# An attention kernel's first items: who issues the first key stacks, who fills the query buffers, when row sums and large loads come

### Which function is being tuned?

```python
# stage 0 (4 items)
scores = einsum('bhqd,bhkd->bhqk', qh, kh) / sqrt(8)
scores = where(mask == 0, -1e9, scores)
e = exp(scores - max(scores, -1)) * mask
x = layer_norm(x + (e / (sum(e, -1) + 1e-9)) @ vh @ Wo.T + bo) * g + b
# stage 1 (4 items)
h = ln1(x); x = x + softmax(causal(rope(q(h)) @ rope(k(h)).T)) @ v(h) @ sa_wo + sa_bo
# stage 2 (4 items)
h = ln2(x); x = x + softmax(rope(q(h)) @ rope(k(y)).T) @ v(y) @ ca_wo + ca_bo
x = x + gelu(ln3(x) @ fc1_w + fc1_b) @ fc2_w + fc2_b
```

### Which lines change?

ScalarE issues item 0's nine key stacks from its own queue, instead of SyncE behind the query stacks. GpSimd fills the query buffers of items 1 and 2 with memsets, where ScalarE did it with activations; ScalarE still fills the first query buffer and both key buffers. Item 1's parts are subtracted by VectorE instead of GpSimd. The sums of residual and bias row, four in a row on GpSimd at item 0's maxima, are done one at each item's maxima. The large loads (the remaining weights and the rotation table) are issued behind item 2's key stacks instead of behind item 0's maxima.

```diff
--- before.py
+++ after.py
@@ -153,7 +153,7 @@
     ("pool", "pool", "pool", "pool", "pool", "pool", "pool", "pool"),
 )
 
-TURNED_BY_DVE = (0, 2, 4)
+TURNED_BY_DVE = (0, 1, 2, 4)
 
 CUTS = (
     "pool", "pe", "pe", "pool", "pool", "pool", "pool", "pe",
@@ -319,7 +319,8 @@
 
         first_in, tab_in, masks_in, rows_in, rest_in = (sem(f"{n}_in") for n in ("first", "tab", "masks", "rows", "rest"))
         inputs_in, x_in = sems(B, "inputs_in"), sems(B, "x_in")
-        fill_set, kc_set, m_set, qk_set, masks_set = (sem(f"{n}_set") for n in ("fill", "kc", "m", "qk", "masks"))
+        fill_set, kc_set, m_set, masks_set = (sem(f"{n}_set") for n in ("fill", "kc", "m", "masks"))
+        q_filled, k_filled = sems(Q_RING, "q_filled"), sem("k_filled")
         pool_set, idents_set, v_set, e_set = (sem(f"{n}_set") for n in ("pool", "idents", "v", "e"))
         v_full, v_out = sem("v_full"), sem("v_out")
         e_full, e_done = sem("e_full"), sem("e_done")
@@ -397,6 +398,14 @@
 
         block = stack.enter_context(nc.Block())
 
+        def stack_parts(eng, dst, parts, of_query, split_to, count, done, which=range(PARTS)):
+
+            for part in which:
+                eng.wait_ge(split_to, (count - 1) * SPLIT + PART_AT[part])
+                for other in range(PARTS):
+                    c = part * PARTS + other if of_query else other * PARTS + part
+                    eng.dma_start(dst[c:STACK:BLOCKS], parts[:, part, :]).then_inc(done, 16)
+
         def rest_words(stacked):
 
             return stacked[REST_ROW:P].bitcast(F32)
@@ -419,48 +428,40 @@
             inputs(2)
             sp.dma_start(row[:], rows.partition_broadcast(P)).then_inc(rows_in, 16)
 
-            def stack_parts(dst, parts, of_query, split_to, count, done, which=range(PARTS)):
-
-                for part in which:
-                    sp.wait_ge(split_to, (count - 1) * SPLIT + PART_AT[part])
-                    for other in range(PARTS):
-                        c = part * PARTS + other if of_query else other * PARTS + part
-                        sp.dma_start(dst[c:STACK:BLOCKS], parts[:, part, :]).then_inc(done, 16)
-
-
-            sp.wait_ge(kc_set, Q_RING)
-            sp.wait_ge(qk_set, 1)
+            sp.wait_ge(q_filled[0], 1)
 
             for at, (kind, n, k) in enumerate(ORDER):
                 a, b = n // B, n % B
                 if kind == "q_parts":
                     if n < Q_RING:
-                        sp.wait_ge(qk_set, n + 1)
+                        sp.wait_ge(q_filled[n], 1)
                     elif k == 0:
                         sp.wait_ge(pv_done, pv_at(n - Q_RING + 1, 0))
-                    stack_parts(q_st[n % Q_RING], q16[n % RING], True, q_split, n + 1, q_stacked[n % Q_RING],
+                    stack_parts(sp, q_st[n % Q_RING], q16[n % RING], True, q_split, n + 1, q_stacked[n % Q_RING],
                                 PARTS_OF[k])
                     if (n, k) == (1, 1):
                         for later in range(B):
                             residual(later)
-                if kind == "kc_parts":
-
-                    stack_parts(kc_st[n % Q_RING], kc16, False, kc_split, kc_splits(n), kc_stacked[n % Q_RING],
+                if kind == "kc_parts" and n:
+
+                    stack_parts(sp, kc_st[n % Q_RING], kc16, False, kc_split, kc_splits(n), kc_stacked[n % Q_RING],
                                 PARTS_OF[k])
                 if kind == "k_stack":
                     if k_fills(n) == 1:
-                        sp.wait_ge(qk_set, Q_RING + RING)
+                        sp.wait_ge(k_filled, RING)
                     else:
                         sp.wait_ge(pv_done, pv_at(n - RING + 1, 0))
-                    stack_parts(k_st[n % RING], k16, False, k_split, n - SELF * B + 1, k_stacked[n % RING])
+                    stack_parts(sp, k_st[n % RING], k16, False, k_split, n - SELF * B + 1, k_stacked[n % RING])
                 if kind == "turn_max":
                     sp.wait_ge(e_done, E_AT[at] + 1)
                     sp.dma_start(q_st[n % Q_RING][M_ROW:M_ROW + PARTS], m_tr[n % RING][:]).then_inc(m_stacked[n % RING], 16)
                     if n == 0:
 
-                        sp.dma_start(w[:, W_FIRST:N_W], weights[:, W_FIRST:N_W]).then_inc(rest_in, 16)
                         inputs(3)
-                        sp.dma_start(tab[:], rope).then_inc(tab_in, 16)
+                if (kind, n, k) == ("kc_parts", 2, 1):
+
+                    sp.dma_start(w[:, W_FIRST:N_W], weights[:, W_FIRST:N_W]).then_inc(rest_in, 16)
+                    sp.dma_start(tab[:], rope).then_inc(tab_in, 16)
                 if kind == "fc2":
                     sp.wait_ge(v_out, V_AT[at] + 1)
                     sp.dma_start(out[b].rearrange("(t p) d -> p t d", p=P), y[b][:]).then_inc(y_stored, 16)
@@ -489,13 +490,18 @@
                                fill=NEVER, base=0, channel_multiplier=-1).then_inc(idents_set, 1)
             pool.wait_ge(idents_set, 1)
 
+            pool.memset(rest_words(q_flat[1]), 0.0).then_inc(q_filled[1], 1)
+            pool.wait_ge(q_filled[1], 1)
             for ring in v_st:
                 settle(pool.memset(ring[:], 0.0))
-            for v in v_of:
+            for ring, v in enumerate(v_of):
                 settle(pool.memset(v[0:SK, 0, :, VAT + HD:VAT + HD + 1], 1.0))
-                settle(pool.memset(v[:, 1:T, :, VAT + HD:VAT + HD + 1], 1.0))
+                pool.memset(v[:, 1:T, :, VAT + HD:VAT + HD + 1], 1.0).then_inc(v_set, 1)
+                pool.wait_ge(v_set, ring + 1)
             pool.memset(e[P // 2:P], 0.0).then_inc(e_set, 1)
             pool.wait_ge(e_set, 1)
+            pool.memset(rest_words(q_flat[2]), 0.0).then_inc(q_filled[2], 1)
+            pool.wait_ge(q_filled[2], 1)
 
             def inverse_deviation(b, n):
                 pool.wait_ge(var_ready[b], n)
@@ -508,12 +514,11 @@
 
             for at, (kind, n, k) in enumerate(ORDER):
                 a, b = n // B, n % B
-                if (kind, n) == ("turn_max", 0):
+                if (kind, k) == ("turn_max", 0) and a == LAYER0:
 
                     pool.wait_ge(rows_in, 16)
-                    for batch in range(B):
-                        pool.wait_ge(x_in[batch], 16)
-                        add_row(batch, resb, R_BO0)
+                    pool.wait_ge(x_in[b], 16)
+                    add_row(b, resb, R_BO0)
                 if turner(n) == "pool":
                     turn_and_split(pool, at, kind, n, k)
                 if kind == "exp" and a == LAYER0 and weigher(n, k) == "pool":
@@ -539,17 +544,14 @@
         @block.scalar
         def _(act):
             act.wait_ge(fill_set, 2)
-            to_fill = [(q, 0) for q in q_flat] + [(k, 1) for k in k_flat]
-
-            def fill_next():
-
-                stacked, value = to_fill.pop(0)
+
+            def filled(stacked, value, done):
+
                 target = rest_words(stacked)
                 act.activation(target, fill[REST_ROW:P, value:value + 1].broadcast_to(list(target.shape)), ACT.Copy)\
-                    .then_inc(qk_set, 1)
-
-            later_fills = {("kc_parts", 0): 1, ("q_parts", 1): 3}
-            fill_next()
+                    .then_inc(done, 1)
+
+            filled(q_flat[0], 0, q_filled[0])
             act.wait_ge(first_in, 32)
             for at, (kind, n, k) in enumerate(ORDER):
                 a, b = n // B, n % B
@@ -591,8 +593,12 @@
                     else:
                         act.wait_ge(done, SPLIT * (count - 1) + 2)
                         act.activation(parts[:, 1], rot[:, 0, 0:cols], ACT.Copy).then_inc(done, 1)
-                        for _ in range(later_fills.get((kind, n), 0)):
-                            fill_next()
+                        if (kind, n) == ("kc_parts", 0):
+                            act.wait_ge(kc_set, Q_RING)
+                            stack_parts(act, kc_st[0], kc16, False, kc_split, 1, kc_stacked[0])
+                        if (kind, n) == ("q_parts", 1):
+                            for stacked in k_flat:
+                                filled(stacked, 1, k_filled)
                 if kind == "turn_max":
                     act.activation(m_tr[n % RING][:], ps_e16[0:PARTS * H, E_AT[at] % E_RING, 0, 0:S], ACT.Copy).then_inc(e_done, 1)
                 if kind == "exp":
@@ -704,7 +710,7 @@
                         dve.wait_ge(pv_done, pv_at(n - RING + 1, 0))
                     if at == FIRST["v"]:
                         dve.wait_ge(rows_in, 16)
-                        dve.wait_ge(e_set, 1)
+                        dve.wait_ge(v_set, RING)
                     if a and n % B < RING:
                         rest_of_v(n)
                     if a == SELF:
```

### Where does the old version spend its time?

One profiled execution on the slowest core, in us unless ns is written; L12 is line 12 of the kernel. 1 busy time (PEld: TensorE's weight loads), 2 busy tenths in 40 slices (PEclk: granted clock), 3 DMA queues, 4 the chain that ended last, 5 costly groups with the idle time before them and its releaser, 6 DMA issues.

```text
span 471.0 us, 7795 instructions
## 1 busy us (share of the span) xinstructions
PE 373.8 (79%) x2864; PEld 196.6 (42%) x2864; DVE 311.9 (66%) x682; ACT 271.4 (58%) x379; POOL 222.4 (47%) x252
## 2 busy tenths in 40 slices
PE   3167987585579387999779996999889868899886
PEld 1044453242234144444344453545533534545354
DVE  3176879769979997978627971897741749181540
ACT  6863643156134421676745666566787868677642
POOL 8232677339549952556444644362654646010110
PEclk9577998689579867999979999999999999999999
DMA  6367330013103030030042003120121223100001
GB/s 194 111 182 246 90 109 13 0 49 123 34 6 100 1 98 2 6 102 1 15 125 68 1 1 106 33 77 9 40 66 21 64 59 100 26 19 6 22 1 45
DMA packets 36737, 27.96 MB, mean 59 GB/s; under 512 B 12495, under 2 KB 35727, under 8 KB 36444
## 3 DMA queue, kind: packets, MB, share of 16 engines
q1 hardware_dynamic: 36700, 27.47, 19.4%
HBM read 5.53 MB, written 1.05 MB: 14 GB/s over the span
## 4 chain that ended last, share of the span: by engine, by line
PE 41%; DVE 23%; ACT 14%; POOL 6%; DMA 6%; SPq 5%; issue 5%; ACTq 0%; DVEq 0%; POOLq 0%
PE ps_o L901 10%; DVE hat L668 8%; PE ps_v L842 7%; DVE negm L727 7%; PE ps_e L868 5%; ACT e L608 5%; SPq L428 4%; DMA q_flat<-m_tr 3%; PE ps_v L934 3%; PE ps_e L796 2%; DMA k_flat<-k 2%; PE ps_e L926 2%; PE ps_v L848 2%; PE ps_e L877 2%; PE ps_v L915 2%
## 5 line engine op out<-in xcount | busy, mean ns | idle before, releaser
L608 ACT ACTIVATE e<-ps_e 77x1024 f32<-77x1024 f32 (+2 forms) x192 | 148.9, 807 | 95.9 <-PE ps_e L868 41.0
L727 DVE TENSOR_REDUCE negm<-ps_v 128x6 f32<-128x462 f32 (+5 forms) x272 | 153.4, 614 | 61.3 <-PE ps_v L842 35.0
L901 PE MATMUL ps_o<-e,v_st 128*32 128x512 f32 (+3 forms) x768 | 83.2, 508 | 5.2 <-POOL e L531 1.9
L524 POOL TENSOR_TENSOR e<-e,weight_t 77x1024 f32<-77x1024 f32 x26 | 61.9, 2400 | 31.0 <-ACT e L608 31.0
L842 PE MATMUL ps_v<-k_flat,q_flat 125*128 125x512 bf16 (+3 forms) x256 | 63.3, 318 | 13.9 <-DVE negm L727 9.2
L531 POOL TENSOR_SCALAR_AFFINE_SELECT e<-e 128x256 f32<-128x256 f32 x96 | 39.7, 415 | 56.4 <-ACT e L608 55.6
L868 PE MATMUL ps_e<-q_flat,k_flat 128*128 128x512 bf16 (+3 forms) x256 | 55.4, 306 | 4.0 <-DMA q_flat<-m_tr 2.4
L668 DVE TENSOR_SCALAR hat<-res,mv,rstd 128x128 f32<-128x128 f32 x64 | 54.3, 908 | 3.0 <-POOL rstd L502 3.0
L367 POOL TENSOR_TENSOR rot<-rot,tab 128x512 f32<-128x512 f32 (+1 forms) x28 | 27.6, 1007 | 52.6 <-ACT rot L571 52.6
L502 POOL TENSOR_TENSOR rstd<-var,minus_half 128x4 f32<-128x4 f32 x16 | 16.7, 1043 | 64.3 <-DVE var L662 64.1
L848 PE MATMUL ps_v<-causal,ident 128*128 128x128 bf16 (+2 forms) x176 | 45.0, 256 | 0.0
(11 more groups left out here) (114 smaller groups left out, 539.0 us busy)
## 6 DMA issues: line engine op xcount, KB each, us to landing
q_flat<-q SPq DMA_DIRECT2D x108, 128.0 KB
k_flat<-k SPq DMA_DIRECT2D x36, 128.0 KB
kc_flat<-kc SPq DMA_DIRECT2D x72, 19.2 KB
w<-in_weights SPq DMA_DIRECT2D x1, 1088.0 KB, 5.5
h_tr<-in_x_t SPq DMA_DIRECT2D x4, 256.0 KB, 3.2
resb<-in_x SPq DMA_DIRECT2D x4, 256.0 KB, 4.8
tab<-in_rope SPq DMA_DIRECT2D x1, 1024.0 KB, 8.8
out<-res SPq DMA_DIRECT2D x4, 256.0 KB, 2.3
```

What stands on the lines that cost most here:

```text
L524: pool.tensor_tensor(both, both, weight_t[:, :].unsqueeze(1).broadcast_to([SK, 2, S]), ALU.mult)\
L608: act.activation(e[0:keys, place % 2, 2 * u:2 * u + 2, 0:cols], ps_e[0:keys, E_AT[at] % E_RING, :, 0:cols], ACT.Exp).then_inc(e_done, 1)
L727: dve.tensor_reduce(negm[n % RING][:, t, h:h + heads], src[:, 0:heads * keys].rearrange("p (h k) -> p h k", h=heads), AX_X, ALU.max, negat ...
L901: ins = pe.matmul(ps_o[32 * j:32 * j + 32, S - cols:S], v_st[n % RING][:, at_v:at_v + 32], e[:, place % 2, j, 0:cols], start=first, stop=l ...
```

### What were the times without the change?

| what | value |
|---|---|
| median of 3 runs | 474.67 us (474.31 to 478.04) |
| profiled execution | 472.73 us, span 471.0 us |
| busy: TensorE, VectorE, ScalarE, GpSimd | 79%, 66%, 58%, 47% of the span |
| TensorE busy from 0 to 22.1 us / 22.1 to 39.8 / 39.8 to 55.0 | 4.34 / 11.32 / 15.19 us |
| first DMA issue of item 0's query stacks | 8.26 us, nine in 6.38 us |
| ScalarE: item 0's key parts converted; item 1's queries | 11.74 us; 15.40 to 18.72 us |
| item 0's first exponential scores on TensorE | 39.78 us |

### Did it help?

Run time went up by 0.77%.

The changed kernel is slower: 478.41 us median of 20 runs (474.57 to 481.71) against 475.26 us for the kernel before in 20 runs (471.55 to 479.94), a ratio of 1.0077 (95% interval 1.0054 to 1.0100). Its profiled execution took 478.32 us with a span of 476.6 us. Executions of one and the same kernel differ by 7 to 8 us here, so one trace tells where a delay arises, and only the medians tell what it costs.

A forecast was written before the change was run, and what follows sets the result against it. The first 40 us were taken as latency-bound, later work as paced by TensorE, then VectorE and GpSimd. Later maxima +2, splitting -2, transfer -1.4, third item's stacks -0.6: 2 us saved, 472.6 us, range 467.5 to 476.5 in 8 of 10 cases.

The forecast's parts named there:

- set the pace with nearly the same work: After the first exponentials: TensorE, then VectorE and GpSimd, pace nearly unchanged work, so a saving before them should carry to the end.
- strongest way to a slower kernel: ScalarE's slow issues hold VectorE until 31 us, loads meet the second item's transfers, spread sums stretch VectorE's later work: 477 us.
- late start: Before the first exponentials: VectorE waits for the second item's context keys, so the last nine row maxima end 2 us later.
- faster splitting of the maxima: Behind the first item's row maxima: row sums no longer stretch a 0.2 us step to 1.22, worth about 2 us.
- shorter transfer of the maxima: Sending the first item's maxima: 3.91 us beside the large loads should take near 2.5, saving 1.4 us.
- third item's stacks without the loads: At the start, the third item's stacks, no longer beside the large loads, save about 0.6 us.
- earlier first score: At the start: key stacks issued from ScalarE's queue near 11.8 us let the first score run about 3 us earlier, near 19.

### Why was the prediction wrong?

The forecast was 472.6 us, between 467.5 and 476.5, faster by about 2 us. The kernel took 478.41 us, 0.77% slower.

**The main cause** is the spread of the row sums, a part of the change that the forecast's sum priced at the start only, and there as a gain. GpSimd adds the bias row to the residual once for each of four items; before, it did the four sums in a row behind the first item's maxima, now it does one at each item's maxima. The sums of the third and fourth item now run on GpSimd while VectorE normalises another item. Each takes 1.26 us and makes VectorE's group of four steps 1.22 us longer (4.08 to 5.30 us and 6.16 to 7.38), and TensorE waits for that group (with the sums spread in the kernel before and nothing else changed, its wait for the first group grew from 6.09 to 7.31 us). With these two sums moved to a time when GpSimd is idle, and nothing else, the changed kernel took 475.40 us, 3 us less and as much as the kernel before (ratio 1.0005, 0.9969 to 1.0041). With the spread sums alone, the kernel before went from 475.14 to 476.89 us (ratio 1.0033, 1.0000 to 1.0066). Three settings price them: 0.72 points of the ratio in the changed kernel, 0.52 with ScalarE's fills moved behind the second item's keys, 0.33 in the kernel before, each known to some 0.3 to 0.5 points by the intervals. The step of the forecast that failed is that behind the first exponentials the engines "set the pace with nearly the same work": the work was the same, but it came to lie beside other work. The trace of before had the sign of it, a 0.2 us step of VectorE that took 1.22 us beside such a sum, and the forecast's sum read it as a gain only. Its strongest way to a slower kernel, 477 us, did name VectorE's stretched later work, but put it above the range, and no row was read for it.

**The late start** was foreseen in kind and mis-sized. VectorE, which now subtracts the second item's parts, waits behind ScalarE's two fills. The forecast had the row maxima end near 33 us, 2 us later than before; they ended at 35.72, 4.65 us later, because ScalarE's nine issues took 7.24 us and not 6, the keys were converted at 29.07 and not 28, and the last nine maxima, fed by TensorE at the lower clock (granted 0.50 from 30 to 33 us), took 5.54 us and not 4.52. With the fills moved behind the keys the wait fell from 5.61 to 0.47 us and the time to 476.69 us. What this part costs is less settled than the sums: in the kernel before, the same wait, made by giving VectorE the second item's subtraction and nothing else, sent the first maxima 3.05 us later with no loss that can be measured (ratio 0.9988, 0.9956 to 1.0020), and the changed kernel with the two sums moved starts late too and takes no longer than the kernel before.

**The faster splitting of the maxima, minus 2 us in the sum,** came at its place: the splitting ended 0.98 us behind the last row maximum, where it was 2.92. It served only to make up part of the late start. In the kernel before it was not on the chain, which runs through SyncE's issues of the second item's key stacks, up to 35.82 us; the transfer of the maxima stands behind them in the same queue. With the sums spread there and nothing else changed, the maxima were split by 32.8 us and sent at 35.52, 0.3 us earlier.

**The shorter transfer of the maxima, minus 1.4 us,** did not come. No row stood behind the 2.5 us that the forecast gave it, and the large loads were not what made it long: in the two kernels with moved loads in which it is on the chain, those with the fills moved, it took 4.02 and 3.98 us, against 3.91 beside the loads. In the changed kernel it was level with another way: VectorE's steps on the third item, and a score behind them, ended as the transfer arrived.

**The term for the third item's stacks without the loads, minus 0.6 us,** had no row either. Their nine query issues took 6.49 us instead of 8.03, but the chains of both kernels do not pass there.

**The earlier first score, by 3 us,** came as 1.6 us (20.48 against 22.08) and was lost in the wait, as forecast.

With the fills behind the keys and the two sums moved, the kernel took 475.25 us (0.9970, 0.9931 to 1.0009): nothing of the loss is left, and the rest of the change (ScalarE's issues, GpSimd's fills, the later loads) is worth nothing that these runs can tell from zero. The two sums moved alone already gave 475.40, so what the fills add to that is not settled.

What stays open: how a late start is won back, and whether the spread sums really cost less in the kernel before (1.7 us) than in the changed one (3 us), which the intervals do not tell apart. In the kernel before and in the one with only the subtraction given to VectorE, one trace of each shows the start's delay shrinking between the fourth and the fifth item, where TensorE ran at the lower clock for longer in the kernel before (granted 0.61 and 0.53 of full speed in two 4 us windows from 178 us, against 1.00 and 0.62 with the subtraction moved); whether that is the rule was not tried.

### What carries over to other kernels?

Work that is moved to another time is priced at the place where it lands: look at what the engines that it disturbs do there, and whether TensorE waits for it. A step that a neighbour stretches is a gain to remove only where the chain runs through it; a queue that issues in order may hold the result back anyway. When an engine takes over a step in a fixed order, it takes over that step's waits, and everything behind them.

### What did the runs show of the hardware?

Beside some of GpSimd's instructions, steps of VectorE last until that instruction ends, as if they were stopped and not slowed. In the changed kernel GpSimd fills its buffers 3.5 us later, so that VectorE's mask steps, 0.31 and 0.42 us before, fall beside its fills of 12.01 to 15.52 and 15.58 to 19.14 us:

```profile
12.01 3.51 POOL L501 MEMSET e<- 64x4096 f32 x1
12.20 3.49 DVE L727 TENSOR_SCALAR bias<-o_un 128x308 bf16<-128x308 int32 x1
15.58 3.56 POOL L503 MEMSET q_flat<- 64x4096 f32 x1
15.62 3.81 DVE L728 TENSOR_SCALAR bias_t<-o_un 77x512 bf16<-77x512 int32 x1
```

Each ends within 0.3 us of the end of GpSimd's instruction. It cost nothing here, as the first score waited for the key stacks until 20.48 us. A subtraction with two inputs was not slowed beside a fill (0.69 us at 8.57 us, during the fill of v_st), but was beside a row sum (1.07 us at 35.83 us in the kernel before). The Trainium skill, SBUF — State Buffer, section "Who interferes with whom", says that VectorE and GpSimd share one pair of ports, that whichever issues first holds it for its whole instruction while the other blocks fully, that copies, casts and steps with a scalar can take it when their operands allow, and that a step with two inputs from SBUF contends only with GpSimd instructions that read. The trace agrees in all these rows.

The nine DMAs of 19.2 KB for the first key stack took 7.24 us to issue on ScalarE's queue while SyncE issued the query stacks, and 5.97 us on SyncE's queue before: a second issuing queue brought the first score 1.6 us, not the 6 us of issuing that it took off SyncE.
